# Cross-attention with 32 kept scores and a 16-expert feed-forward: each expert row carries its target row and its gate, GpSimd scatters the gated outputs, and one projection is issued later

**Profiler page.** The page is one execution under the profiler, slowest core; times in us unless marked ns, Lnnn a source line. Parts: engine busy times, 40 slices in busy tenths (PEclk is TensorE's granted clock), DMA queues, the critical chain, the costliest instruction groups (busy, mean ns, idle before and its releaser), DMA issues.

```text
span 1609.1 us, 30329 instructions
## 1 busy us (share of the span) xinstructions
PE 1496.9 (93%) x8549; PEld 1161.0 (72%) x8550; DVE 1299.2 (81%) x2247; ACT 842.4 (52%) x1609; POOL 716.5 (45%) x930
## 2 busy tenths in 40 slices
PE   6799999999999999999999999986499999989997
PEld 4477877878777787777877778776377777756664
DVE  0999999999999999999999999993444444458877
ACT  3456666665656666666656666653155555521111
POOL 3234354655546555565555655545400000047775
PEclk9899999999999999999999999997699999999999
DMA  5001102012020120211202112024554444334444
GB/s 167 1 1 54 55 14 68 28 55 82 14 68 28 54 81 14 68 38 44 81 14 68 54 31 64 19 61 128 160 159 144 145 145 150 124 91 134 145 134 147
DMA packets 111584, 126.02 MB, mean 78 GB/s; under 512 B 10296, under 2 KB 103279, under 8 KB 111471
## 3 DMA queue, kind: packets, MB, share of 16 engines
q1 hardware_dynamic: 77230, 71.08, 14.5%
q0 software_dynamic: 12352, 33.59, 6.8%
q10 hardware_dynamic: 21888, 19.93, 3.7%
HBM read 78.42 MB, written 46.14 MB: 77 GB/s over the span
## 4 chain that ended last, share of the span: by engine, by line
PE 50%; issue 27%; DVE 18%; POOL 2%; ACT 2%; DVEq 1%; DMA 1%; SPq 0%; ACTq 0%; POOLq 0%
PE scoreP L1192 22%; PE pvP L1282 7%; PE outP L1192 5%; DVE work L1004 5%; PE pvP L1192 4%; PE turnP L1192 4%; DVE work L1015 3%; DVE best L1010 3%; DVE work L967 3%; PE turnP L1235 2%; PE turnP L1410 2%; PE turnP L1276 1%; POOL expert_in L560 1%; PE scoreP L1423 1%; PE turnP L1439 1%
## 5 line engine op out<-in xcount | busy, mean ns | idle before, releaser
L1282 PE MATMUL pvP<-probT,mem 128*128 128x128 f32 (+1 forms) x3328 | 427.0, 276 | 0.0
L1282 PEld LDWEIGHTS pvP<-probT,mem 128*128 128x128 f32 (+1 forms) x3328 | 404.9, 193 | 3.8 <-ACT probT L757 0.2
L1192 PE MATMUL scoreP<-memT,qT 128*128 128x512 f32 (+1 forms) x1024 | 356.0, 500 | 1.7 <-ACT work L734 1.7
L1010 DVE MAX8 best<-work 128x8 f32<-128x1601 f32 x192 | 349.8, 1822 | 9.4 <-DVE work L1004 3.0
L569 POOL TENSOR_TENSOR work<-work 128x1024 f32<-128x1024 f32 (+1 forms) x128 | 220.5, 1744 | 218.0 <-ACT work L768 216.4
L1192 PEld LDWEIGHTS scoreP<-memT,qT 128*128 128x128 f32 x1024 | 188.5, 189 | 146.7 <-issue 123.1
L643 POOL DMA_INDIRECT work<-expert_out,gidx x128 | 126.4, 987 | 327.9 <-issue 308.5
L1015 DVE MATCH_REPLACE8 work<-best,work 128x1601 f32<-128x1601 f32 x128 | 231.8, 1811 | 0.4 <-issue 0.4
L757 ACT ACTIVATE probT<-turnP 128x512 f32<-128x512 f32 (+1 forms) x256 | 124.8, 515 | 142.9 <-PE turnP L1276 142.8
L1091 DVE SCALAR_TENSOR_TENSOR xnT<-xnT,scoreP 128x128 f32<-128x128 f32 x144 | 41.4, 288 | 141.9 <-ACT xnT L824 141.9
L993 DVE MAX8 best<-work 128x8 f32<-128x1601 f32 x64 | 115.9, 1811 | 47.8 <-ACT work L734 47.6
(11 more groups left out here) (169 smaller groups left out, 2282.6 us busy)
## 6 DMA issues: line engine op xcount, KB each, us to landing
mem<-in_ctx_dram SPq DMA_DIRECT2D x16, 1536.0 KB
mem<-expert_in SPq DMA_DIRECT2D x144, 128.0 KB, 2.0
expert_out<-work ACTq DMA_DIRECT2D x144, 128.0 KB, 1.7
res<-in_x_dram SPq DMA_DIRECT2D x16, 512.0 KB, 7.1
out_dram<-res SPq DMA_DIRECT2D x15, 512.0 KB, 3.2
expert_in<-xn,slot_i POOLq DMA_INDIRECT x128, 2.4
memT<-in_L_ffn_Wd_dram SPq DMA_DIRECT2D x2, 1024.0 KB, 8.2
work<-expert_out,gidx POOLq DMA_INDIRECT x128, 2.8
```

Source lines behind the costliest of these rows:

```text
L1010: nc.vector.max(b8, rest[:, q, :]).then_inc(s_topk, 1)
L1192: mm = pe.matmul(to, lhsT, rhs, start=(n == 0), stop=(n == len(terms) - 1))
L1282: mm = pe.matmul(pvP[:, h * P:(h + 1) * P], mem[0:rows(c), mq, c, h * P:(h + 1) * P], probT[0:rows(c), c, :], start=(c == 0), stop=(c == S ...
```

**Starting point.**

| | us |
|---|---|
| median of three runs | 1613.61 |
| the profiled execution | 1610.84 |
| its span in the trace | 1609.1 |
| TensorE, VectorE, ScalarE, GpSimd busy over the span | 1496.9, 1299.2, 842.4, 716.5 |
| attention, 567 to 634: TensorE, VectorE, ScalarE, GpSimd busy | 65.58, 65.11, 41.76, 36.91 of 67 |
| between the stages, 1110 to 1145: the same | 12.31, 11.39, 4.85, 23.07 of 35 |
| expert stage, 1180 to 1260: the same | 75.94, 34.33, 42.05, 0.00 of 80 |
| shared stage, 1480 to 1560: the same | 80.00, 64.40, 17.05, 56.70 of 80 |

**Reference program.**

```python
def _L0_xattn_ref(query, mem_state, top_k, ...):      # query = layernorm(x), top_k = 32
    q = query @ Wq.T + bq; k = mem_state @ Wk.T + bk; v = mem_state @ Wv.T + bv
    scores = einsum('btd,bsd->bts', q, k) * scale
    vals, idx = top_k(scores, 32)                     # the other scores become -inf
    attn = softmax(masked, axis=-1)
    return einsum('bts,bsd->btd', attn, v) @ Wo.T + bo
def _L0_ffn_ref(x, ...):                              # x = layernorm(x + attention)
    shared = silu(xf @ Sg) * (xf @ Su) @ Sd
    probs = softmax(xf @ Wr); topk_p, topk_i = top_k(probs, 2)
    cw = zeros((T, 16)).at[arange(T)[:, None], topk_i].add(topk_p)
    for each expert (wg, wu, wd, c):
        acc = acc + (silu(xf @ wg) * (xf @ wu) @ wd) * c[:, None]
    return routed + shared
x = x + _L0_xattn_ref(layernorm(x), ...)
x = x + _L0_ffn_ref(layernorm(x), ...)
```

**Change tried.** Each row of expert_in is two elements longer. Ahead of its scatters, GpSimd writes the row's target and its gate into the two, first for the first choice and, after those four scatters have landed, for the second choice. In the expert stage VectorE copies the two columns of each loaded tile aside, ScalarE multiplies by the gate as it copies the output out of PSUM, and GpSimd scatters the output to its target row in routed (targets past the end are skipped). The shared stage loads whole batches of routed in order and adds each choice in one operation. The plan of the gather rows is dropped, and tiles past the last are rows of zeros from a spare place. In the attention stage the projection is issued behind the first half of the weighted sum instead of ahead of it. The diff, cut to its core:

```diff
+        DX = D + 2
+        expert_in = nc.dram_tensor("expert_in", [E * EROWS + P, DX], F32, kind="Internal").ap()
+        routed = nc.dram_tensor("routed", [2 * B * T, D], F32, kind="Internal").ap()
...
@@ sync: loading the expert rows, storing the last batch
-                    sp.wait_ge(s_eturn, p * RING + (r + 1 - RING))
+                    sp.wait_ge(s_target, p * (2 * RING) + 2 * (r + 1 - RING))
                     load_rows(p * RING + r, r)
...
-            for tile in range(NT - TPB, NT):
-                sp.wait_ge(s_final, 2 * tile + 2)
-                sp.dma_start(out_t[:, tile:tile + 1, :], res[:, tile:tile + 1, :]).then_inc(s_out, 16)
+            for h in range(2):
+                last = slice(NT - TPB + 2 * h, NT - TPB + 2 * h + 2)
+                sp.wait_ge(s_final, 2 * (B - 1) + 2 * h + 2)
+                sp.dma_start(out_t[:, last, :], res[:, last, :]).then_inc(s_out, 16)
...
@@ gpsimd
-            def scatter(q, ns):
+            def scatter(b, q, k):
+                if k == 0:
+                    pool.wait_ge(s_gates, b + 1)
+                else:
+                    pool.wait_ge(s_scat[q], (b - q) * (TPB * 16) + 16 + TPB * 16)
+                if since(b, 1):
+                    pool.wait_ge(s_next, b)
                 pool.sem_inc(s_held["pool"], 1)
-                for n in ns:
-                    for k in range(2):
-                        nc.gpsimd.indirect_dma_start(
-                            out=expert_in[:, :], out_offset=bass.IndirectOffsetOnAxis(ap=slot_i[:, q, n, k:k + 1], axis=0),
-                            in_=xn2[:, q, n, :], in_offset=None).then_inc(s_scat[q], 16)
+                nc.gpsimd.tensor_copy(xn2[:, q, :, D], row_id[:, k, :]).then_inc(s_meta, 1)
+                nc.gpsimd.tensor_copy(xn2[:, q, :, D + 1], gates[:, :, k]).then_inc(s_meta, 1)
+                pool.wait_ge(s_meta, b * 4 + 2 * k + 2)
+                pool.wait_ge(s_slot_i, b + 1)
+                pool.sem_inc(s_held["pool"], 1)
+                for n in range(TPB):
+                    nc.gpsimd.indirect_dma_start(
+                        out=expert_in[:, :], out_offset=bass.IndirectOffsetOnAxis(ap=slot_i[:, q, n, k:k + 1], axis=0),
+                        in_=xn2[:, q, n, :], in_offset=None).then_inc(s_scat[q], 16)
+                if k == 1:
+                    nc.gpsimd.tensor_tensor(row_id[:], row_id[:], batch_rows[:], ALU.add).then_inc(s_next, 1)
...
                 if isinstance(b, int) and b == B + 1 and j == 3:
                     integers(b - 2, par)
-                    pool.wait_ge(s_slot_i, B)
-                    scatter(par, range(TPB))
+                    for k in range(2):
+                        scatter(b - 2, par, k)
...
+            with pool.Fori(0, MT // RING) as p:
+                for r in range(RING):
+                    pool.wait_ge(s_y, p * RING + (r + 1))
+                    pool.sem_inc(s_held["pool"], 1)
+                    nc.gpsimd.indirect_dma_start(
+                        out=routed[:, :], out_offset=bass.IndirectOffsetOnAxis(ap=to_row[:, r:r + 1], axis=0),
+                        in_=yout[:, r % (RING // 2), :], in_offset=None,
+                        bounds_check=2 * B * T - 1, oob_is_err=False).then_inc(s_ystore[r], 16)
+            def load_routed(b, h):
+                for k in range(2):
+                    src = routed[bass.ds(b * T + k * B * T, T), :]
+                    nc.gpsimd.dma_start(gath[:, h, k, :, :], src.rearrange("(n p) d -> p n d", p=P)).then_inc(s_gath[h], 16)
...
@@ scalar, expert step
-                if live(i, 5, MT):
-                    q = (r - 5) % RING
-                    act.wait_ge(s_y, i - 4)
-                    act.dma_start(expert_out[bass.ds(i * P - 5 * P, P), :], yout[:, q % (RING // 2), :]).then_inc(s_ystore[q], 16)
...
-                    nc.scalar.activation(yout[:, q % (RING // 2), :], yP[q % 2][:, 0:D], ACT.Copy).then_inc(s_y, 1)
+                    act.wait_ge(s_target, i * 2 - 6)
+                    nc.scalar.activation(yout[:, q % (RING // 2), :], yP[q % 2][:, 0:D], ACT.Copy,
+                                         scale=to_gate[:, q:q + 1]).then_inc(s_y, 1)
...
@@ vector: the plan, the expert step, the sum at the end
-            then(nc.vector.tensor_tensor(shifted, slot[:].rearrange("p t k -> p (t k)")[:, :, None].to_broadcast([P, 2 * NT, E]),
-                                         ebase[:, None, :].to_broadcast([P, 2 * NT, E]), ALU.is_ge))
-            then(nc.vector.tensor_tensor(shifted, shifted, shift_step[:, None, :].to_broadcast([P, 2 * NT, E]), ALU.mult))
-            then(nc.vector.tensor_reduce(yrow, shifted, AX_X, ALU.add))
...
+                if live(i, 0, MT):
+                    q = r % RING
+                    dve.wait_ge(s_eturn, i + 1)
+                    if since(i, RING):
+                        dve.wait_ge(s_ystore[q], (i - RING - q) * 2 + 16)
+                    dve.sem_inc(s_held["dve"], 1)
+                    nc.vector.tensor_copy(to_row[:, q:q + 1], xin[:, q, D:D + 1]).then_inc(s_target, 1)
+                    nc.vector.tensor_copy(to_gate[:, q:q + 1], xin[:, q, D + 1:D + 2]).then_inc(s_target, 1)
...
+            def add_up_last(b, h):
+                dve.wait_ge(s_shared, b * DC + DC)
+                dve.wait_ge(s_gath[h], (b - h) * 16 + 32)
+                for half in range(2):
+                    rb, of = res[:, b * TPB + 2 * half:b * TPB + 2 * half + 2, :], slice(2 * half, 2 * half + 2)
+                    nc.vector.tensor_tensor(rb, rb, gath[:, h, 0, of, :], ALU.add).then_inc(s_final, 1)
+                    dve.wait_ge(s_final, 2 * b + 2 * half + 1)
+                    nc.vector.tensor_tensor(rb, rb, gath[:, h, 1, of, :], ALU.add).then_inc(s_final, 1)
...
@@ tensor, attention step
                     pe.wait_ge(s_masked, t * 2 - 3)
                     copied = [turn_prob(g) for g in GROUPS[:2]]
-                if live(t, 3, NT):
-                    pe.wait_ge(s_att, t - 2)
-                    if since(t, 4):
-                        pe.wait_ge(s_res, t - 3)
-                    product(outP[:, 0:D], [(attT[:, k, :], Cvo[:, k, :]) for k in range(DC)]).then_inc(s_proj, 1)
...
                     beside(i)
+                if live(t, 3, NT):
+                    pe.wait_ge(s_att, t - 2)
+                    if since(t, 4):
+                        pe.wait_ge(s_res, t - 3)
+                    product(outP[:, 0:D], [(attT[:, k, :], Cvo[:, k, :]) for k in range(DC)]).then_inc(s_proj, 1)
```

More of the change, by code:

```diff
@@ L125, in xattn_moe_kernel @@
         xn = sb("xn", [P, TPB, D])
-        xn2 = sb("xn2", [P, 2, TPB, D])
+        xn2 = sb("xn2", [P, 2, TPB, DX])
         xn2T = sb("xn2T", [P, DC, T])
@@ L173, in xattn_moe_kernel @@
         onehot = sb("onehot", [P, TPB, 2, E])
-        slot = sb("slot", [P, NT, 2])
-        gates = sb("gates", [P, NT, 2])
+        slot = sb("slot", [P, TPB, 2])
+        gates = sb("gates", [P, TPB, 2])
         slot_i = sb("slot_i", [P, 2, TPB, 2], I32)
         tiles_i = sb("tiles_i", [P, E], I32)
-        gidx = sb("gidx", [P, 2, TPB, 2], I32)
+        row_id = sb("row_id", [P, 2, TPB])
+        batch_rows = sb("batch_rows", [P, 2, TPB])
+        zero_rows = sb("zero_rows", [P, DX])
+        to_row = sb("to_row", [P, RING], I32)
+        to_gate = sb("to_gate", [P, RING])
         pad_row = sb("pad_row", [P, E], I32)
@@ L217, in xattn_moe_kernel @@
         Wgu1_sb = reuse(flat_mem, E * 2 * F).rearrange("p (e f) -> p e f", e=E)
-        xin = reuse(flat_mem, RING * D).rearrange("p (r d) -> p r d", r=RING)
-        zero_rows = reuse(flat_mem, D)
+        xin = reuse(flat_mem, RING * DX).rearrange("p (r d) -> p r d", r=RING)
         at[0] = 0
@@ L227, in xattn_moe_kernel @@
         Wgu0_sb = reuse(flat_work, E * 2 * F).rearrange("p (e f) -> p e f", e=E)
-        shifted = reuse(flat_work, 2 * NT * E).rearrange("p (t e) -> p t e", e=E)
-        count, tiles, incl0, incl1, excl, shift, shift_step, gap, padf = (reuse(flat_work, E) for _ in range(9))
-        lastt, yrow, tidx, gone_rows = (reuse(flat_work, n) for n in (1, 2 * NT, TC, TC))
+        count, tiles, incl0, incl1, gap, padf = (reuse(flat_work, E) for _ in range(6))
+        gone_rows = reuse(flat_work, TC)
         tile_plan = reuse(flat_work, 2 * TC).rearrange("p (k c) -> p k c", k=2)
         at[0] = 0
-        gath = reuse(flat_work, 2 * TPB * 2 * D).rearrange("p (r k d) -> p r k d", r=2 * TPB, k=2)
-        at[0] = E * 2 * F
+        gath = reuse(flat_work, 2 * TPB * 2 * D).rearrange("p (h k n d) -> p h k n d", h=2, k=2, n=TPB)
+        assert at[0] == E * 2 * F
+        at[0] += 512
         yout = reuse(flat_work, RING // 2 * D).rearrange("p (r d) -> p r d", r=RING // 2)
@@ L295, in xattn_moe_kernel @@
         s_gates = sem("gates_made")
+        s_meta = sem("row_targets_written")
+        s_next = sem("row_targets_moved_on")
         s_place = sem("ranks_placed")
@@ L306, in xattn_moe_kernel @@
         s_tiles = sem("tile_plan_turned")
-        s_zero = sem("zero_rows_made")
```

(86 more changed lines are left out.)

18 lines of the change are left out of this document (3 added, 15 removed).

**After the run.** Change in run time: +2.0%.

The changed kernel takes 1647.43 us (median of four runs, 1644.8 to 1648.27) against 1614.05 us for the kernel before (four runs): a ratio of 1.0203, 95% interval 1.0185 to 1.022, so 33 us or 2% slower. The forecast was 1602 us.

What follows compares the result with a forecast made beforehand. Attention was taken as bound by full TensorE and VectorE, the expert and shared stages by TensorE, between stages by GpSimd's scatters: 1613.6 - 13 + 2 - 1 = 1602 us, 1593 to 1614 in 8 cases of 10.

Steps and rivals of the forecast that it cites:

- outP has been read by then: Attention: with the projection issued some 4 us later, TensorE no longer waits for VectorE's read of outP, 19.6 us in 970 us.
- 13 us back: Attention: VectorE regains 13 us of its 19.0 us wait for scores, since other waits take some of it.
- the two waits feed each other: Attention: TensorE, held back inside a batch for outP (19.6 us), is late with the next batch's first scores (VectorE waits 19.0).
- Between the stages the loss: Attention to experts: mid-batch waits in the last two batches cost 4.8 us, the dropped plan returns 2.8, net 2 us lost.
- 2.4 us for a landing: Last two batches: four scatters land 2.4 us after issue began, not 1.3 us spacing; with copies 2.4 us lost per batch.
- The 2.8 us that the dropped plan gives back: Between stages: without 2048-wide operations, one issue no longer takes 2.77 us instead of 1.01 and the next 1 us more.
- Expert and shared stage: Bound by TensorE, so lighter gathers gain nothing; a 1.3 us scatter fits a 1.8 us tile.
- 1 us less at the end: End of the kernel: eight operations of 0.48 us become four of at most 0.68 us, saving 1 us.
- the strongest way to be slower: Expert stage: late scatter landings hold up ScalarE and VectorE, 1.8 to 2.0 us a tile, 29 us, ending at 1631 us.

**Why the prediction was wrong.**

The change made the kernel slower, 1614 to 1647 us, where 1602 us was forecast. The main cause is the projection's new place: it costs 23.9 us of the 37.2 us by which the two traces differ, and the stretch between attention and the experts costs 11.4. Ahead of the weighted sum it filled the time in which ScalarE copies the first turned weights out of PSUM; behind the first half of the sum it leaves that time empty and then takes its own 0.86 us. With the projection moved and nothing else, attention from the first score to the last projection took 1102.2 us against 1078.5 us before, and the fully changed kernel 1102.4 us; with the projection put back into the changed kernel it took 1078.9 us.

**The step that failed: with the projection issued some 4 us later "outP has been read by then", and that gives 13 us back.** outP is the PSUM bank that TensorE's projection writes and VectorE must have read before the next projection. The prediction looked at the wait that the move takes away and not at what the projection stood in front of. The wait for the read of outP did go, 19.6 us to nothing. But a tile's TensorE work between its two sets of turns takes 2.54 us without the projection and 2.63 us with it (medians of 55 tiles), so the move saves 0.09 us there and adds 0.86 us further on. By estimate that is 0.77 us in each of 61 tiles, 47 us, less the 19.6 us of the wait 27 us; 23.9 us were measured. The trace before could have told it: the weighted sum's matmuls (L1282 of its page) showed 0.0 us of idle time ahead of them although their operand comes by a copy on ScalarE of about 0.5 us, and the only instruction between the turns and that sum was the projection. Afterwards 31.5 us of idle time in attention stand before the sum, and VectorE, which then waits for scores, waits 22.5 us longer.

**That the two waits feed each other, TensorE's for the read of outP and VectorE's for scores, is borne out where the first was taken away in another way.** With VectorE's read of outP put about 3.6 us earlier in its step and the projection left over the copy, the kernel took 1603.87 us, 0.9942 of before; VectorE's wait for scores fell from 19.0 to 1.8 us together with TensorE's from 19.6 to nothing. Attention became 8.9 us shorter, not 13, as some 10 us of other waits of TensorE came up (6.3 us for ScalarE's copy of qT, an operand of the scores, and 3.7 us for which the trace names no engine).

**Between the stages the loss was mis-sized: 2 us forecast, 11.4 measured (39.7 to 51.1 us).** GpSimd now waits in the middle of each batch until the four scatters of the first choice have landed, before it writes the second choice's target and gate. In the last two batches nothing hides that. The prediction took 2.4 us for a landing, the median of the whole kernel, and so 2.4 us for each wait with its copies. Measured from the fourth issue to the fifth, less the usual 1.27 us, it is 5.0 and 6.7 us, as the fourth scatter landed after 4.9 and 6.6 us (5.1 and 5.9 us in the changed kernel with the projection put back). Beside the first of them the DMA engines still load the expert weights, beside the second they write the 16 pads, the blocks of zero rows behind each expert's last row. This too was in the trace before: there the eight scatters of the last batch but one landed after a median of 5.0 us beside the weight loads, and those of the last batch after 3.5. The Trainium skill, in DMA: Bandwidth & Descriptors, section Latency and other measured facts, has HBM's access latency at 0.2 us on average and 2 us at high load. This case agrees in direction only, since a landing holds more than one access: 2.4 us against 4.9 and 6.6 us.

From the last projection to the issue of the last scatter it is 12.4 us more than before (45.6 against 33.2 us): 11.7 us for the two waits, 1.8 us for a gap of 2.1 us after the first scatter of the last batch but one, where 0.3 us is usual, some 0.9 us ahead of the first scatters of the two batches, and 1.8 us less for the issue that is no longer stretched. The last scatter then lands 1.1 us sooner. With the two waits and the copies ahead of the second scatters taken out, the last scatter went out 11.8 us sooner after the last projection, but the expert stage started only 5.8 us sooner, because the pads then landed last. So that the waits cost GpSimd this time is shown; of the 11.4 us they account for 5.8 when taken out alone, and with them out it is the pads that land last. Rows of 1032 bytes alone cost 1.7 us of this stretch, rows of 1088 bytes 0.1 (one trace each). What makes the gap of 2.1 us, which all three kernels with the new scatters show, and why the pads of the changed kernel take 74 us of DMA time where 1032-byte rows alone make it 60, stays open.

**The 2.8 us that the dropped plan gives back** were seen as forecast: no scatter issue is longer than 1.13 us, where one took 2.77 us beside a 2048-wide operation and the next 2.02 us. The longest issue took 2.77 to 2.78 us in all five kernels with these operations and 1.13 us in all three without. The Trainium skill, in SBUF — State Buffer, section SBUF: two separate sides, says that GpSimd, which writes the descriptors of its own DMAs, is locked out while VectorE holds the port pair that the two share; the trace agrees, with 2.77 us beside an operation of VectorE that reads two operands from SBUF and 0.96 us otherwise.

**Expert and shared stage: forecast as unchanged but for 1 us less at the end, and nearly so.** One scatter a tile, 0.98 us to issue and 2.6 us to land, brings TensorE no new wait: 258.6 us from the first to the last expert tile, and 257.4 to 258.8 us in the three kernels with it, where the five without it took 255.9 to 258.4; a loss of about 1 us can't be ruled out. The lighter sum brought 0.7 us at the end, against 1 forecast. And the strongest way to be slower that the prediction named, output buffers that come free too late, did not occur.

**What to carry to other kernels.**

An instruction of a full engine may be free where it stands, because it covers the time that another engine needs to bring the next operand. Before it is moved to escape a wait, ask which copy runs beside it, and look for a consumer that shows no idle time although its operand comes from another engine. Here a wait was better taken away by making the releaser earlier (9.7 us faster) than by making the waiter later (21.8 us slower). And where a wait for a DMA's landing is put between two stages, size it by the landings of that stretch, with its weight loads and pads, and not by the median of the whole kernel.

**What the runs showed of the hardware.**

- Eight pads of 128 rows took 52 us of DMA time with rows of 1024 bytes, 53 us with 1088 and 60 us with 1032 (one trace each), in equal numbers of packets: eight bytes more a row cost more than 64.
- The projection, four matmuls that take 0.86 us of TensorE from the first to the matmul behind them, lengthened its stretch by 0.09 us where ScalarE's copy ran beside it.
- An indirect scatter of 128 rows of 1024 bytes landed after a median of 2.4 us over the whole kernel, 5.0 us beside weight loads and 3.5 us beside the pads. With 1032-byte rows and the changed order the fourth of four landed after 4.9 us beside the weight loads and 6.6 us beside the pads.
- The issue of a scatter on GpSimd took 0.96 us, and 2.77 us beside a VectorE operation of 2.29 us over 2048 elements a partition.
